# Second convolution of a graph network: who evicts the products, and where the edge lists are built

## The chip, the cores and the metric

One core of a Trainium2 chip runs the whole program. The metric is the device time of one execution in microseconds; the kernel before takes 4011.58 us in the median of three executions (4008.95 to 4017.34).

## What is computed

Four graph layers run one after the other on 50,000 nodes with 128 features each, every one behind a layer norm with ReLU and with a residual. The edges are 25,000 pairs, sorted by target. Cut to what matters:

```python
edge_index = jnp.stack([src, dst])
h = relu(layernorm(x));  x = x + L0(h)    # two graph convolutions
h = relu(layernorm(x));  x = x + L1(h)    # means over both edge directions
h = relu(layernorm(x));  x = x + L2(h)    # three isomorphism layers
h = relu(layernorm(x));  x = x + L3(h)    # attention with relation rows

def gcn_conv(x, W, b, src, dst, n):       # L0 does this twice, a relu behind each
    xw = x @ W
    deg = ones((n,)).at[dst].add(1.0);  dinv = rsqrt(deg)
    msg = xw[src] * (dinv[src] * dinv[dst])[:, None]
    out = segment_sum(msg, dst, num_segments=n)
    return out + xw * (dinv * dinv)[:, None] + b
```

## The kernel before

The nodes are cut into 49 blocks of 1024 (`STEPS`), each of two halves of 512 (`HG` = 4 groups of 128). `run_windows` (line 1852) writes out, for each engine, one straight program over six stages of 49 blocks: two convolutions, the means, three isomorphism layers (`Gin`). Every engine takes its instructions in the order written; between the engines there are counted semaphores (`Tick`), whose `wait(eng, n)` makes an engine wait until event n of that kind has happened. In the texts n is a block, q = 2n + h one of its halves, t a tile of 128 edges.

**What happens to a block of a convolution.** SyncE loads the block's own rows (`load_own`), GpSimd issues six indirect gathers of 128 rows each, three for a half (line 1997). A table row is already the node's value times `dinv`. TensorE (`gather_sum`, line 2003) transposes the own rows of a half into a PSUM bank and adds the gathered rows by products with 0/1 masks, which VectorE has built two blocks ahead (`build_masks`, line 2213). ScalarE copies the sum to SBUF (`flatten`, line 2127). Two halves later TensorE multiplies it by the weights (`product_of`, line 2088) into one of two banks. VectorE evicts that product (`post`, line 2279): four instructions a half, each 128 x 128 out of PSUM, times `dinv` of the row, plus the bias, into `node_y`.

In the first convolution ScalarE then applies ReLU and scale (`activated`, line 2175) and stores the next table. In the second, VectorE adds the residual (`residual`, line 2299, ReLU and the sum with x in one instruction, 1024 wide), takes the statistics of the norm (`statistics`, `aggregate`, `variance`); ScalarE takes the root and normalises (`roots`, `normalised`) two iterations later, and both the sum and the new table are stored.

**The lists by source.** The mean layer also needs sums over the reverse edges, so the edges have to be listed by their source. There are 196 tiles of 128 edges, and they are worked off beside the convolutions: `Conv(..., lists=3)` takes three tiles a block in the first convolution (147 tiles), `lists=1` one a block in the second (49). For tile t VectorE makes a 0/1 matrix (`choose`, two blocks ahead), TensorE adds it to running counts (`list_step`, line 2063: one product with the matrix of tile t - 1, one with that of t), VectorE reads the rank of each edge out of the counts (`rank_tile`, line 2233) and builds three small matrices (`place_tile`, line 2239, signal `chosen_at`), and TensorE adds three products to the lists. That last part is done inside the *next* tile's `list_step`, which therefore waits for `ranked` and `chosen_at` of tile t - 1.

**The order around the change.** In iteration n VectorE does: reciprocal of the root (second convolution), rank and place of the first tile, eviction of half 0 of block n - 1, second tile, eviction of half 1, third tile, shift, residual of block n - 1, masks and choices for block n + 2, statistics of block n - 1 (lines 2353 to 2387). TensorE does in half q = 2n: the gather sum of q, the list step of the first tile, the product of half q - 2, the list step of the second tile; in half 2n + 1: the gather sum, the list step of the third tile, the product of half 2n - 1 (lines 2106 to 2121). ScalarE does, for each half, `flatten`, and behind both the root and the normalisation of earlier blocks (lines 2190 to 2207); the mean layer's eviction (`mean_post`, line 2138) already runs on ScalarE there.

Of the kernel before, what the change touches and what calls it, by code (L numbers as in the profile page):

```python
# [8 lines left out]
ALU = mybir.AluOpType  # L9
ACT = mybir.ActivationFunctionType  # L10

P = 128
# [3 lines left out]
G = 8  # L16
# [4 lines left out]
HG = G // 2  # L21
# [16 lines left out]
DS = 4  # L38
# [49 lines left out]
def gnn_kernel(nc, x, src, dst, edge_type, a_W1, a_b1, a_W2, a_b2, m_W0, m_W1, m_W2,  # L88
# [10 lines left out]
    table_a, table_b = scratch("table_a", [NP, P]), scratch("table_b", [NP, P])  # L99
    xs = scratch("xs", [NP, P])  # L100
# [15 lines left out]
    with ctx:  # L116
# [30 lines left out]
        bias = sb("bias", [P, 7, P])  # L147
# [13 lines left out]
        dinv = sb("dinv", [P, COLS])  # L161
# [32 lines left out]
        chain = Chain(ctx.enter_context(nc.semaphore("dve_chain")))  # L194
# [39 lines left out]
        in_a, in_b, in_c, in_x, node_y, node_h = (sb("t_" + n, sh) for n in ("in_a", "in_b", "in_c", "in_x", "node_y", "node_h"))  # L234
# [3 lines left out]
        scale = sb("scale", [P, DS, 2, G])  # L238
# [758 lines left out]
        sp, pool, pe, act, dve, v = nc.sync, nc.gpsimd, nc.tensor, nc.scalar, nc.vector, nc.vector  # L997
# [504 lines left out]
        spread = tile_view(in_x, 1)  # L1502
# [314 lines left out]
        class Mean:  # L1817
            kind, gin, mean, lists = "mean", False, True, 0
# [4 lines left out]
        class Gin:  # L1823
            kind, gin, mean, lists = "gin", True, False, 0
# [27 lines left out]
        def run_windows(stages):  # L1852

            blocks = [(st, i) for st in stages for i in range(STEPS)]
# [27 lines left out]
            made = Tick([product], two)  # L1882
# [31 lines left out]
            def turned_half(q, m):  # L1914

                at = (3 * q + m) % 12
                return feat[at // 2][:, half(at % 2)]

            def before(tick, eng, q, back_by):

                if q - back_by >= 2 * base_of[q // 2]:
                    tick.wait(eng, q - back_by)

            with nc.Block() as block:
# [200 lines left out]
                @block.scalar  # L2125
                def _(act):
                    def flatten(q):
                        summed_.wait(act, q)
                        before(mixed_ if per_half[q].gin else made, act, q, 4)
                        nc.scalar.activation(flat_half(q), sum_bank(q)[:, :], ACT.Copy).then_inc(flat.of(q), 1)  # L2130

                    def flatten_all(q):
                        before(made, act, q, 4)
                        for m in range(3):
                            summed_.wait(act, q, 2 - m)
                            nc.scalar.activation(turned_half(q, m), sum_bank(q, m)[:, :], ACT.Copy).then_inc(flat.of(q), 1)  # L2136

                    def mean_post(q):
                        n, h = q // 2, q % 2
                        made.wait(act, q)  # L2140
                        if h == 0 and n >= DS:
                            put_y.wait(act, n - DS)
                            normed_.wait(act, n - DS)
                        for g in range(HG):
                            at = blocks[n][1] * G + h * HG + g
                            last = nc.scalar.activation(node_y[:, n % DS, h * HG + g, :], spread(made_bank(q), g), ACT.Relu,  # L2146
                                                        scale=rcount[:, at:at + 1])
                        last.then_inc(left.of(q), 1)

                    def hidden_relu(q):  # L2150
                        l = blocks[q // 2][0].l
                        mixed_.wait(act, q)
                        before(made, act, q, 4)
                        nc.scalar.activation(hidden_half(q), banks[4 + q % 2][:, :], ACT.Relu, bias=gin_bias[:, l:l + 1])\
                            .then_inc(hidden_.of(q), 1)

                    def roots(n):
                        var.wait(act, n)
                        nc.scalar.activation(scale[:, n % DS, 0, :], scale[:, n % DS, 0, :], ACT.Sqrt).then_inc(root.of(n), 1)

                    def normalised(n):
                        k = n % DS
                        put_h.wait(act, n - DS)
                        scale_.wait(act, n)
                        for g in range(G):
                            last = nc.scalar.activation(node_h[:, k, g, :], node_y[:, k, g, :], ACT.Relu,  # L2166
                                                        bias=scale[:, k, 1, g:g + 1], scale=scale[:, k, 0, g:g + 1])
                        last.then_inc(normed_.of(n), 1)

                    def store_h(n):  # L2170
                        st, i = blocks[n]
                        normed_.wait(act, n)
                        act.dma_start(rows(st.to, i), by_half_of(node_h[:, n % DS, :, :])).then_inc(put_h.of(n), 16)

                    def activated(n):
                        k, i = n % DS, blocks[n][1]
                        left.wait(act, 2 * n + 1)
                        put_h.wait(act, n - DS)
                        for g in range(G):
                            last = nc.scalar.activation(node_h[:, k, g, :], node_y[:, k, g, :], ACT.Relu,  # L2180
                                                        scale=dinv[:, i * G + g:i * G + g + 1])
                        last.then_inc(normed_.of(n), 1)

                    for s_, st in enumerate(stages):
                        lo, hi = STEPS * s_, STEPS * (s_ + 1)
                        lag = 3 if st.gin else 2
                        if s_:
                            made.wait(act, 2 * lo - 1)
                        normal = st.y_to is not None
                        for n in range(lo, hi + lag + 2):  # L2190
                            for h in range(2):
                                if n < hi:
                                    (flatten_all if st.mean else flatten)(2 * n + h)
                                if st.gin and lo <= n - 1 < hi:
                                    hidden_relu(2 * (n - 1) + h)
                                if st.mean and lo <= n - 1 < hi:
                                    mean_post(2 * (n - 1) + h)
                                if h == 0 and not (st.gin and not normal):
                                    done = n - lag - 2 if normal else n - 3
                                    if lo <= done < hi:  # L2200
                                        store_h(done)
                            if normal and lo <= n - lag < hi:
                                roots(n - lag)
                            if normal and lo <= n - lag - 1 < hi:
                                normalised(n - lag - 1)
                            if not normal and not st.gin and lo <= n - 2 < hi:
                                activated(n - 2)
                    for n in range(total - DS, total):
                        put_h.wait(act, n)

                @block.vector
                def _(dve):
# [86 lines left out]
                    def residual(n):  # L2299
                        st, k = blocks[n][0], n % DS  # L2300
                        x_got.wait(dve, n)
                        left.wait(dve, 2 * n + 1)
                        if not st.gin and not st.mean:
                            last = v.scalar_tensor_tensor(out=node_y[:, k], in0=node_y[:, k], scalar=0.0, in1=in_x[:, k],
                                                          op0=ALU.max, op1=ALU.add)
                        else:
                            last = v.tensor_tensor(node_y[:, k], node_y[:, k], in_x[:, k], ALU.add)  # L2307
                        last.then_inc(whole.of(n), 1)
# [41 lines left out]
                    for s_, st in enumerate(stages):  # L2350
                        lo, hi = STEPS * s_, STEPS * (s_ + 1)
                        lag = 2 if st.gin else 1
                        for n in range(lo, hi + lag + 2):
# [11 lines left out]
                                    weigh_own(n + 1)  # L2365
                            if steps:
                                list_tile(steps[0])
                            if lo <= b < hi and not st.mean:
                                post(b, (0,))
                            if len(steps) > 1:  # L2370
                                list_tile(steps[1])
                            if lo <= b < hi and not st.mean:
                                post(b, (1,))
                            if len(steps) > 2:
                                list_tile(steps[2])
# [437 lines left out]
            s.base = base  # L2813
        chain.base = chained
        with nc.Else():
            run_windows([Conv(W_A1, 0, table_a, table_b, lists=3), Conv(W_A2, 1, table_b, table_a, (x, 1), xs, lists=1),
                         Mean(table_a, table_b, (xs, 0), xs),
                         Gin(0, table_b, table_a), Gin(1, table_a, table_b), Gin(2, table_b, table_a, (xs, 0), xs)])
            run_attention()
# [23 lines left out]
```

## Time and profile before

| | before |
|---|---|
| median of 3 executions | 4011.58 us (4008.95 to 4017.34) |
| the profiled execution | 4011.61 us, its span 4009.5 us |
| busy, share of the span | PE 73%, PEld 61%, VectorE (DVE) 60%, ScalarE (ACT) 47%, GpSimd (POOL) 67% |
| mean granted TensorE clock | 0.906 |
| DMA | 799.95 MB, mean 200 GB/s |

The shares are means over very unlike stages: preparation up to 453 us, the two convolutions to about 1350, the means to about 2175, the isomorphism layers to about 3440, then the attention. So the profile is read by stage: busy time and clock of a stretch, then a timeline of one block, in which each row gives the start, the length, the instruction with its line, and in brackets how long the engine was idle before it and what ended the idle time. A granted clock of 1.0 is 2.4 GHz and of 0.5 it is 1.2 GHz.

### The profile page before, as it was taken

Reading aid. Unit: us, or ns where it says so; the run is one execution under the profiler, and the core shown is the slowest. Engines: PE = TensorE matmul, PEld = TensorE weight load, DVE = VectorE, ACT = ScalarE, POOL = GpSimd, SP = SyncE. Lnnn points to the kernel's source line nnn. Section 1 sums busy time; section 2 is a strip of 40 time slices with the busy share of each in tenths; the row PEclk is TensorE's granted clock in tenths of the full one; section 3 lists DMA queues with packets and bytes.
Section 4 is the critical chain, followed back from the end, with each engine's and each line's share of the span. In section 5 each row is a group of like instructions: output and inputs, shape, how many; then the busy total and the mean of one; then the engine's idle time right before and its main releaser. Section 6 shows DMA issues by size and latency. Waiting matters only on the chain. (4 is left out here: it accounts for less than half of the span.)

```text
span 4009.5 us, 65708 instructions
## 1 busy us (share of the span) xinstructions
PE 2917.9 (73%) x19190; PEld 2450.0 (61%) x19190; DVE 2402.5 (60%) x8708; ACT 1893.3 (47%) x4552; POOL 2680.0 (67%) x2656
## 2 busy tenths in 40 slices
PE   4600377776766477767766899889887998699997
PEld 1100266665555477667765777677776777477776
DVE  6857688887999644444443233323334777577777
ACT  5848443333555444555555333223333776444444
POOL 6755376646777477777775777677776777475550
PEclk9855699998999788888888999999998999899999
DMA  2369655557999555656554555545556999677774
GB/s 68 97 209 329 197 171 162 159 159 220 294 293 289 179 172 170 184 167 189 175 175 149 157 183 181 176 150 179 177 181 204 308 312 312 195 229 232 219 230 148
DMA packets 444473, 799.95 MB, mean 200 GB/s; under 512 B 69106, under 2 KB 111174, under 8 KB 444146
## 3 DMA queue, kind: packets, MB, share of 16 engines
q1 hardware_dynamic: 302658, 510.60, 39.6%
q0 software_dynamic: 86448, 182.61, 17.6%
q10 hardware_dynamic: 55040, 102.78, 6.7%
q8 instruction: 156, 2.56, 0.3%
q14 instruction: 171, 1.40, 0.1%
HBM read 498.86 MB, written 296.87 MB: 198 GB/s over the span
## 5 line engine op out<-in xcount | busy, mean ns | idle before, releaser
L1997 POOL DMA_INDIRECT t_in_a<-table_a,idx_w x882 | 919.6, 1043 | 397.6 <-issue 269.8
L1997 POOL DMA_INDIRECT t_in_a<-table_b,idx_w x882 | 928.1, 1052 | 369.1 <-issue 362.1
L2130 ACT ACTIVATE feat<-wide 128x512 f32<-128x512 f32 x490 | 290.6, 593 | 942.7 <-PE wide L2022 938.7
L2022 PE MATMUL wide<-t_in_c,t_in_a 128*128 128x172 f32 x2940 | 538.9, 321 | 215.4 <-DMA t_in_a<-table_b,idx_w 157.5
L2097 PEld LDWEIGHTS wide<-weights,feat 128*128 128x128 f32 x3920 | 512.2, 195 | 188.8 <-issue 182.7
L2022 PEld LDWEIGHTS wide<-t_in_c,t_in_a 128*128 128x128 f32 x2940 | 445.8, 195 | 241.2 <-DMA t_in_a<-table_b,idx_w 177.2
L2288 DVE TENSOR_TENSOR t_node_y<-wide,bias 128x512 f32<-128x512 f32 x294 | 200.8, 684 | 646.0 <-PE wide L2097 645.9
L2166 ACT ACTIVATE t_node_h<-t_node_y,scale 128x128 f32<-128x128 f32 x1176 | 468.4, 485 | 195.7 <-DVE scale L2339 194.2
L2097 PE MATMUL wide<-weights,feat 128*128 128x128 f32 x3920 | 528.7, 279 | 30.8 <-DVE t_node_y L2294 28.4
L2518 POOL DMA_INDIRECT t_in_a<-table_a,idx_w x294 | 288.4, 981 | 212.6 <-PE wide L2539 107.7
L2216 DVE TENSOR_TENSOR t_in_c<-span_w,loc_w 128x1032 f32<-128x1032 f32 x294 | 360.1, 1225 | 55.5 <-PE wide L2022 55.5
L2307 DVE TENSOR_TENSOR t_node_y<-t_node_y,t_in_x 128x1024 f32<-128x1024 f32 x98 | 120.4, 1228 | 444.5 <-ACT t_node_y L2146 442.0
L2016 PE MATMUL wide<-raw,t_in_b 128*128 128x128 f32 x2352 | 314.4, 277 | 2.9 <-issue 2.9
L2049 PE MATMUL wide<-t_in_c,t_in_a 128*128 128x172 f32 x588 | 140.5, 389 | 234.9 <-DMA t_in_a<-table_a,idx_w 228.8
L2016 PE MATMUL wide<-ident,t_in_b 128*128 128x128 f32 x784 | 120.3, 277 | 262.2 <-DVE t_in_c L2216 217.6
L2085 PE MATMUL wide<-feat,weights 128*128 128x512 f32 x588 | 308.0, 606 | 0.0
L2059 PE MATMUL wide<-weights,feat 128*128 128x128 f32 x2352 | 300.3, 288 | 0.0
L2059 PEld LDWEIGHTS wide<-weights,feat 128*128 128x128 f32 x2352 | 300.0, 206 | 0.0
L2016 PEld LDWEIGHTS wide<-raw,t_in_b 128*128 128x128 f32 x2352 | 291.4, 194 | 6.3 <-issue 6.3
L2136 ACT ACTIVATE feat<-wide 128x512 f32<-128x512 f32 x294 | 165.6, 602 | 272.6 <-PE wide L2049 268.7
L2049 PEld LDWEIGHTS wide<-t_in_c,t_in_a 128*128 128x128 f32 x588 | 113.9, 240 | 246.7 <-issue 229.1
L2294 DVE SCALAR_TENSOR_TENSOR t_node_y<-wide,dinv,bias 128x128 f32<-128x128 f32 x784 | 215.5, 342 | 75.5 <-PE wide L2097 75.5
(326 smaller groups left out, 5429.4 us busy)
## 6 DMA issues: line engine op xcount, KB each, us to landing
t_in_b<-table_a SPq DMA_DIRECT2D x196, 512.0 KB
t_in_b<-table_b SPq DMA_DIRECT2D x147, 512.0 KB
xs<-t_node_y SPq DMA_DIRECT2D x147, 512.0 KB
t_in_x<-xs SPq DMA_DIRECT2D x147, 512.0 KB
table_b<-t_node_h ACTq DMA_DIRECT2D x98, 512.0 KB
table_a<-t_node_h ACTq DMA_DIRECT2D x98, 512.0 KB
t_in_x<-in_x SPq DMA_DIRECT2D x194, 256.0 KB
table_a<-t_node_h SPq DMA_DIRECT2D x49, 512.0 KB
```

What stands on the lines that cost most here:

```text
L1997: pool.indirect_dma_start(out=got_rows[:, n % DS, h * WIN + j, :], out_offset=None, in_=st.table, in_offset=bass.IndirectOffsetOnAxis(ap=i ...
L2016: nc.tensor.matmul(spread(to, g), blocks_of[:, k, h * HG + g, :], turn_by, start=g == 0, stop=False, is_transpose=not st.gin, skip_group_c ...
L2022: last = nc.tensor.matmul(by_g[:, :, p0:p0 + WP], got_rows[:, k, h * WIN + j, :], window[:, n % MR, h * WIN + j, :].rearrange("p (g q) -> ...
L2049: last = nc.tensor.matmul(by_g[:, :, p0:p0 + WP], rows_of_[:, h * WIN + j, :], masks_of[:, h * WIN + j, :].rearrange("p (g q) -> p g q", g ...
L2059: last = nc.tensor.matmul(spread(made_bank(q), g), spread(turned_half(q, m), g), weights[:, w, :], start=m == 0, stop=m == 2)
L2085: nc.tensor.matmul(banks[4 + q % 2][:, :], weights[:, W_G1 + blocks[q // 2][0].l, :], flat_half(q), start=True, stop=True).then_inc(mixed_ ...
L2097: last = nc.tensor.matmul(spread(made_bank(q), g), spread(f, g), weights[:, w, :], start=True, stop=True)
L2130: nc.scalar.activation(flat_half(q), sum_bank(q)[:, :], ACT.Copy).then_inc(flat.of(q), 1)
L2166: last = nc.scalar.activation(node_h[:, k, g, :], node_y[:, k, g, :], ACT.Relu, bias=scale[:, k, 1, g:g + 1], scale=scale[:, k, 0, g:g + 1])
L2216: v.tensor_tensor(window[:, n % MR], span_w[:, :, :].to_broadcast([P, 2 * WIN, WC]), loc_w[:, 2 * WIN * i:2 * WIN * (i + 1), :].to_broadca ...
L2294: last = v.scalar_tensor_tensor(out=node_y[:, k, h * HG + g, :], in0=spread(made_bank(q), g), scalar=dinv[:, at:at + 1], in1=bias[:, st.b, :],
L2518: pool.indirect_dma_start(out=got_rows[:, n % DS, h * WIN + j, :], out_offset=None, in_=table_a, in_offset=bass.IndirectOffsetOnAxis(ap=id ...
```

## The change

In the second convolution (the one with a residual, `scaled_by_act`) ScalarE evicts the products: `Copy` with the scale `dinv` for each row, four instructions a half, in the place where the mean layer has its own eviction. Its waits for the buffer of four blocks back move with it. VectorE adds the bias to the whole block, 1024 wide, in one instruction just ahead of the residual, and waits for it to end. VectorE's `post` falls away in this stage. The eviction in the first convolution stays as it is.

The tiles of the lists are spread as 2 + 2 a block instead of 3 + 1: 98 tiles beside each convolution. In the first one the third tile of a block goes; in the second a second tile comes, between the two products of TensorE's iteration, and on VectorE behind the first.

```diff
+            def scaled_by_act(st):
+                return st.kind == "conv" and st.y_to is not None
...
+                    def conv_post(q):
+                        n, h = q // 2, q % 2
+                        made.wait(act, q)
+                        if h == 0 and n >= DS:
+                            put_y.wait(act, n - DS)
+                            normed_.wait(act, n - DS)
+                        for g in range(HG):
+                            at = blocks[n][1] * G + h * HG + g
+                            last = nc.scalar.activation(node_y[:, n % DS, h * HG + g, :], spread(made_bank(q), g), ACT.Copy,
+                                                        scale=dinv[:, at:at + 1])
+                        last.then_inc(left.of(q), 1)
...
+                                if scaled_by_act(st) and lo <= n - 1 < hi:
+                                    conv_post(2 * (n - 1) + h)
...
                         if not st.gin and not st.mean:
+                            chain.link(dve, v.tensor_tensor(node_y[:, k], node_y[:, k],
+                                                            bias[:, st.b:st.b + 1, :].to_broadcast([P, G, P]), ALU.add))
                             last = v.scalar_tensor_tensor(out=node_y[:, k], in0=node_y[:, k], scalar=0.0, in1=in_x[:, k],
                                                           op0=ALU.max, op1=ALU.add)
...
                                 list_tile(steps[0])
-                            if lo <= b < hi and not st.mean:
+                            if lo <= b < hi and not st.mean and not scaled_by_act(st):
                                 post(b, (0,))
                             if len(steps) > 1:
                                 list_tile(steps[1])
-                            if lo <= b < hi and not st.mean:
+                            if lo <= b < hi and not st.mean and not scaled_by_act(st):
                                 post(b, (1,))
...
-            run_windows([Conv(W_A1, 0, table_a, table_b, lists=3), Conv(W_A2, 1, table_b, table_a, (x, 1), xs, lists=1),
+            run_windows([Conv(W_A1, 0, table_a, table_b, lists=2), Conv(W_A2, 1, table_b, table_a, (x, 1), xs, lists=2),
```

## Rows read from the trace of the kernel before

**Rows 1.** Busy time by stretch: span, then PE, PEld, DVE, ACT, POOL, PEclk, DMA, GB/s

```profile
500.00:880.00 380.00, 299.11 (x2132) 232.37 (x2133) 310.88 (x1129) 147.79 (x420) 259.10 (x258) 1.00 0.52 162
1000.00:1320.00 320.00, 219.95 (x1530) 179.70 (x1529) 309.44 (x1311) 165.86 (x409) 250.21 (x230) 0.99 0.93 291
2190.00:2583.50 393.50, 347.58 (x2259) 295.36 (x2260) 115.53 (x137) 121.70 (x190) 304.04 (x294) 0.97 0.55 171
453.20:640.00 186.80, 147.18 (x1022) 114.45 (x1023) 147.18 (x539) 66.43 (x185) 141.93 (x145) 0.96 0.53 164
```

**Rows 2.** Timeline of VectorE in the first convolution: start, length, engine, line, instruction

```profile
604.94 0.76 DVE L2243 TENSOR_SCALAR same<-span,rank_of,pen 128x128 bf16<-128x128 f16 x3
...
609.45 1.12 DVE L2294 SCALAR_TENSOR_TENSOR t_node_y<-wide,dinv,bias 128x128 f32<-128x128 f32 x4 [1.54 <-PE wide L2097]
610.49 0.45 DVE L2235 CUSTOM_DVE_ANT_0 from_last<-wide,row_ids 128x294 f32<-128x294 f32 x1
...
611.68 1.22 DVE L2216 TENSOR_TENSOR t_in_c<-span_w,loc_w 128x1032 f32<-128x1032 f32 x1
...
613.94 0.76 DVE L2243 TENSOR_SCALAR same<-span,rank_of,pen 128x128 bf16<-128x128 f16 x3
```

**Rows 3.** Timeline of TensorE in the first convolution, one block and the end

```profile
605.76 0.55 PE L2077 MATMUL wide<-row_ids,same 128*128 128x294 bf16 x3 [0.37 <-DVE same L2243]
606.14 0.60 PE L2016 MATMUL wide<-ident,t_in_b 128*128 128x128 f32 x4
...
607.46 0.29 PE L2067 MATMUL wide<-row_ids,rest_b 128*128 128x294 bf16 x1
...
608.35 1.05 PE L2097 MATMUL wide<-weights,feat 128*128 128x128 f32 x8
...
901.94 1.13 PE L2097 MATMUL wide<-weights,feat 128*128 128x128 f32 x8 [0.42 <-DVE t_node_y L2294]
```

**Rows 4.** Timeline of VectorE in the second convolution, one block

```profile
1098.96 1.23 DVE L2304 SCALAR_TENSOR_TENSOR t_node_y<-t_node_y,t_in_x 128x1024 f32<-128x1024 f32 x1 [0.39 <-issue]
...
1101.24 0.33 DVE L2230 TENSOR_SCALAR row_ids<-span_h,pen 128x294 bf16<-128x294 f16 x1
1101.49 1.63 DVE L2314 BATCH_NORM_STATS2 stats<-t_node_y 128x6 f32<-128x128 f32 x8
...
1104.59 0.76 DVE L2243 TENSOR_SCALAR same<-span,rank_of,pen 128x128 bf16<-128x128 f16 x3
1105.26 2.15 DVE L2294 SCALAR_TENSOR_TENSOR t_node_y<-wide,dinv,bias 128x128 f32<-128x128 f32 x8
...
1107.53 1.27 DVE L2304 SCALAR_TENSOR_TENSOR t_node_y<-t_node_y,t_in_x 128x1024 f32<-128x1024 f32 x1
```

**Rows 5.** The residual's line: durations min, median, max in ns, first and last start

```profile
L2304 DVE SCALAR_TENSOR_TENSOR t_node_y<-t_node_y,t_in_x x49: 1224/1227/1277, 935.3 to 1346.4; 128x1024 f32<-128x1024 f32 x49
```

**Rows 6.** Timeline of GpSimd: first gather of either convolution

```profile
453.27 1.06 POOL L1997 DMA_INDIRECT t_in_a<-table_a,idx_w  x1 [80.22 <-DVE t_in_a L2345]
...
912.88 0.94 POOL L1997 DMA_INDIRECT t_in_a<-table_b,idx_w  x1 [45.22 <-issue]
```

**Rows 7.** Timeline in the mean stage: product, ScalarE's eviction of it, VectorE behind it

```profile
1639.65 2.84 PE L2059 MATMUL wide<-weights,feat 128*128 128x128 f32 x24
...
1642.52 1.14 ACT L2146 ACTIVATE t_node_y<-wide,rcount 128x128 f32<-128x128 f32 x4 [1.50 <-PE wide L2059]
...
1643.77 1.22 DVE L2307 TENSOR_TENSOR t_node_y<-t_node_y,t_in_x 128x1024 f32<-128x1024 f32 x1 [2.40 <-ACT t_node_y L2146]
```

**Rows 8.** Timeline of TensorE: first products after two long idle times

```profile
944.88 2.09 PE L2022 MATMUL wide<-t_in_c,t_in_a 128*128 128x172 f32 x6 [5.42 <-DMA t_in_a<-table_b,idx_w]
...
1625.44 2.06 PE L2049 MATMUL wide<-t_in_c,t_in_a 128*128 128x172 f32 x6 [7.24 <-DMA t_in_a<-table_a,idx_w]
```

**Rows 9.** Busy time by stretch, columns as in rows 1: where the clock comes back

```profile
948.00:952.00 4.00, 3.80 (x31) 3.56 (x30) 3.64 (x22) 0.69 (x2) 3.09 (x4) 0.97 0.89 311
1630.00:1632.00 2.00, 2.00 (x16) 2.00 (x15) 0.00 (x0) 0.00 (x0) 1.65 (x2) 0.78 0.24 61
```

## The prediction

> **What bounds the kernel now.** I read the granted-clock and busy rows by stage first, then the timelines of one block, then the edges of the stages. The changed code runs in two stages of 49 blocks each: the first convolution (from 453 to about 903 us) and the second (913 to about 1350 us). Everything behind 1360 us is untouched and only moves.
>
> In the first convolution VectorE is busy 311 of 380 us and TensorE 299; in the second VectorE is busy 309 of 320 us, the clock 0.99 and the DMA share 0.93. The third row is a stage that the change doesn't touch, a graph isomorphism layer, where VectorE has little to do and GpSimd issues its 294 gathers without a break: 393.5 us, 1.34 us for a gather, 8.0 us for a block of six [rows 1].
>
> In the first convolution one block takes 9.00 us (VectorE's place step of the first tile of a block starts at 604.94 and again at 613.94), and VectorE sits idle 1.54 us in each, waiting for TensorE [rows 2]. So no engine is full: it is a loop of two engines. VectorE places a tile (to 605.70), TensorE then does the three list products of that tile (605.76), the gather sum of the block's second half (606.14), a further tile's list step (607.46), and only then the product (608.35 to 609.40), for which VectorE waits (609.45) [rows 2, 3]. TensorE is in order, and the list steps stand between its products.
>
> In the second convolution there is one tile a block, nothing on TensorE in iteration n waits for VectorE's list work of iteration n, and VectorE runs almost without a gap: the residual starts at 1098.96 and again at 1107.53, 8.57 us apart [rows 4]. Over the stage it starts 49 times from 935.3 to 1346.4 us, 48 periods of 8.565 us [rows 5].
>
> **Part 1: one list tile less a block in the first convolution.** It takes away, per block, one rank and place on VectorE (610.49 to 611.68, 1.19 us), one choice (0.25 us, 1101.24 to 1101.49), and on TensorE the list step from 607.46 to 608.35 (0.89 us) [rows 2 to 4]. The loop was: from place start 604.94 to the second eviction at 609.45, 4.51 us, and from there to the next place start, 4.49 us. Without the third tile: 4.51 - 0.89 = 3.62 and 4.49 - 1.19 - 0.25 = 3.05, together 6.7 us. That is below the 8.0 us of the gather issues, and below the 7.7 us that they would take at the best rate of the first blocks (1.29 us for a gather, 145 of them in 186.8 us) [rows 1]. What is late next is GpSimd. Its gathers begin at 453.27; the next stage's begin at 912.88 [rows 6]. Issued without a break they end at 453.3 + 294 x 1.29 to 1.34 = 831 to 846. Behind the last gather I estimate 6.5 us to the last product: some 3 us to its landing, then a gather sum, a copy and two products, by the lengths in [rows 3]. From the last product's end (901.94 + 1.13) to the next stage's first gather it was 912.9 - 903.1 = 9.8 us [rows 3, 6]. So the second convolution begins at 847 to 862: **51 to 66 us earlier, taken as 56**.
>
> **Part 2: the second convolution's eviction.** Removed from VectorE: eight scaled evictions with the bias, from 1105.26 on, 2.1 us a block [rows 4]. Added: the bias add, 1024 wide, two SBUF operands. The nearest rows are the adds of the same shape, 1.22 to 1.27 us [rows 4, 7]; with the wait for its own end I take 1.32 (bounds 1.15, if it overlaps, and 1.40). ScalarE gets the eight evictions; four of the same shape and kind, out of PSUM with a scale for each partition, last 1.14 us in the mean stage. They start 0.03 us after TensorE's product ends (1642.49), and VectorE starts 0.11 us after them: 1.28 us from the product's end to VectorE's start [rows 7]. ScalarE is busy about half of the second convolution [rows 1], so its room is not the issue; what it does between (statistics' root and the normalisation, 3.4 us) fits in the new period. The buffer waits that move with the eviction (stored output and normalisation of four blocks back) were met long before. SyncE's queue takes the stored output behind the residual as now, with the next loads behind it; those are for blocks two ahead, and the residual is late by less than a block.
>
> **Part 3: a second list tile a block in the second convolution.** In VectorE's work: one rank and place (1.19) and one choice (0.25). By work alone VectorE has 8.57 - 2.1 + 1.32 + 1.44 = 9.3 us a block. But the order changes more than the work. The list step of the second tile, on TensorE, stands between the product of the first half and the gather sum of the second half, and waits until VectorE has ranked and placed the first tile of the same iteration. The product of the second half comes behind that. ScalarE's eviction waits for this product, and VectorE's residual waits for the eviction. Behind the residual in VectorE's queue stand masks, choices, statistics, and then the rank and place of the next block's first tile. That is a closed loop of one block, and it can't run ahead:
>
> - VectorE: bias add 1.32; residual start to end of place 1105.35 - 1098.96 = 6.39 [rows 4]; second choice 0.25. Sum 7.96.
> - TensorE and ScalarE: place end to the list products 0.06, these 0.38, the gather sum 606.14 to 607.46 = 1.32, the product 1.05 [rows 3]; eviction leg 1.28 [rows 7]. Sum 4.09.
>
> **12.05 us a block** at full clock, 48 x (12.05 - 8.565) = +167 us. The old order had no such loop, because VectorE evicted right behind its first list tile and TensorE's product of iteration n did not wait for that tile. What VectorE saves hides nothing: it idles 4.09 - 1.19 - 0.15 = 2.7 us a block.
>
> **The clock.** In that loop TensorE finishes its other half block about 1.6 us after the bias add starts and next gets a rank at 7.1: 5.5 us idle in each block. The trace has such idles. After one of 5.42 us the gather sum at 944.88 needs 2.09 us for its six products alone, where transposes and products together need 1.32 at full clock, and the clock is back at 2.4 GHz about 948.2 (948 to 952 reads 0.97), 3.3 us after work resumed. After one of 7.24 us the products at 1625.44 run at the 1.2 GHz level until about 1630.9 (0.78 for 1630 to 1632), 5.4 us [rows 8, 9]. The mean is 4.4 us; 0.8 of it passes while VectorE places, so 3.6 us of the path run at half rate and cost 1.8. Bounds: nothing, if the clock holds, and 2.6, if all of list products, gather sum and product (2.75) are slow. **13.8 us a block**: 48 x (13.8 - 8.565) = +251 us.
>
> The Trainium skill, "TensorE: Matmul & The Clock Gate" (HAM oscillation), tells of a kernel in which each wait between short bursts of matmuls cools the array, so that every burst starts cold. It speaks against this change, and the two rows above agree with it; leaving it out gives +167 in the place of +251.
>
> **Sum.** The profiled execution took 4011.6 us, the median of the three is 4011.58, so no correction: 4011.6 - 56 + 251 = **4207 us**.
>
> **Rivals.**
> 1. The clock holds, or falls in only some blocks: 12.05 to 13.0 a block, 4011.6 - 56 + 167 to 213 = 4123 to 4169. For it: the second convolution reads 0.99 now, although TensorE is busy only 220 of its 320 us [rows 1]. Against: there the idle lies in short pieces, and the forecast one is as long as that before 944.88 [rows 8].
> 2. Faster: VectorE's work alone sets the second convolution. Then a block takes 9.3 us, +35, and the time is 4011.6 - 56 + 35 = 3991. This holds if TensorE's second-half product does not have to wait for the list tile of the same iteration. It decides once that product ends before VectorE's list work does, some 3 us earlier than I have it. For it: VectorE was 97% busy [rows 1]. Against: the same order shows in the first convolution as 1.54 us of idle in each block [rows 2]. By the Trainium skill, "Perfetto Trace Analysis" (Identifying the Most-Contended Engine), one improves the engine with the highest occupancy, by which this rival would be the likeliest; a row that disagrees is the first convolution's, where no engine is over 82% and the loop sets the pace.
> 3. The first convolution gains nothing: if TensorE's clock falls there too, its leg of the loop doubles to about 6 us and with 3.05 the period is 9.0 as before. Then 4011.6 + 251 = 4263. Against: the untouched isomorphism stage, at the pace of the gathers, kept 0.97 [rows 1].
>
> **Chances.** Forecast, with 13.0 to 14.7 us a block (4011.6 - 56 + 213 to 294: 4169 to 4250): 0.64. Rival 1: 0.20. Rival 3: 0.05. Rival 2: 0.06. The rest, 0.05, goes half to more than 4263. The range reaches over rival 1 and the bounds of part 1: 4110 to 4263. Faster by over 0.2% (8 us, about what a measurement of this kernel can tell from no change): 0.06; within: 0.02; slower: 0.92.
>
> **What would show it.** The eviction rows move to ScalarE, four at about 1.14 us; a 1024-wide add stands before each residual. In the second convolution: residual starts 13.8 us apart (8.57: nothing happened; 9.3: rival 2; 12: rival 1); VectorE idle before the bias add, ended by ScalarE, 2.7 us at full clock and 4.5 with the fallen one; VectorE's share from 97% down to about two thirds; TensorE waiting 5 us for a rank in each block, the clock clearly under 0.99, gather sums' six products at about 2.1 us in many blocks; DMA share from 0.93 to about 0.6. In the first: blocks of 7.7 to 8.0 us, GpSimd without waits, the second convolution's first gather at about 857. It would be wrong if the bias add turned out several times dearer than the adds of its shape, if the pace of the second convolution did not follow VectorE's first list tile, or if the later stages took another time than now.

## The result and the profile after

The changed kernel takes 4209.46 us (median of 5, 4197.85 to 4213.36) against 4016.72 before (median of 5): ratio 1.0475, 95% interval 1.0459 to 1.049. Its profiled execution has a span of 4207.4 us, 197.9 more than before. The page of the changed kernel, busy time and granted clock:

```profile
PE 2979.4 (71%) x19190; PEld 2536.9 (60%) x19190; DVE 2365.0 (56%) x8365; ACT 1985.7 (47%) x4944; POOL 2649.2 (63%) x2656
...
PEclk9755799977777768888888899999998999899999
```

VectorE has become 37 us less busy and ScalarE 92 us busier, which is the direction that the edit intends, and the kernel is 198 us longer. The clock row has a new trough of 7 in the slices of the second convolution. By stretch (columns as in rows 1), first and second convolution of the changed kernel:

```profile
500.00:780.00 280.00, 224.66 (x1603) 191.78 (x1604) 212.83 (x734) 120.09 (x348) 215.99 (x211) 0.98 0.58 181
900.00:1500.00 600.00, 348.39 (x2018) 300.30 (x2018) 391.53 (x1496) 278.40 (x828) 254.95 (x267) 0.75 0.58 183
```

Against the second row of [rows 1]: VectorE 65% instead of 97%, the clock 0.75 instead of 0.99, the DMA share 0.58 instead of 0.93. Everything is less busy; nothing is full. The residual's line, which answers to [rows 5]:

```profile
L2323 DVE SCALAR_TENSOR_TENSOR t_node_y<-t_node_y,t_in_x x49: 1224/1225/1226, 890.2 to 1539.2; 128x1024 f32<-128x1024 f32 x49
```

48 periods in 649.0 us are **13.52 us a block**, against 8.565. One block on VectorE (timeline; answers to [rows 4]):

```profile
1102.33 0.76 DVE L2260 TENSOR_SCALAR same<-span,rank_of,pen 128x128 bf16<-128x128 f16 x3
...
1104.24 0.16 DVE L2358 SCALAR_TENSOR_TENSOR scale<-moments,scale 128x8 f32<-128x8 f32 x1
1108.70 1.23 DVE L2321 TENSOR_TENSOR t_node_y<-t_node_y,bias 128x1024 f32<-128x1024 f32 x1 [4.30 <-ACT t_node_y L2161]
1109.96 1.23 DVE L2323 SCALAR_TENSOR_TENSOR t_node_y<-t_node_y,t_in_x 128x1024 f32<-128x1024 f32 x1
...
1115.83 0.76 DVE L2260 TENSOR_SCALAR same<-span,rank_of,pen 128x128 bf16<-128x128 f16 x3
...
1122.28 1.23 DVE L2321 TENSOR_TENSOR t_node_y<-t_node_y,bias 128x1024 f32<-128x1024 f32 x1 [4.38 <-ACT t_node_y L2161]
```

The same block on TensorE:

```profile
1102.35 0.43 PE L2070 MATMUL wide<-row_ids,rest_b 128*128 128x294 bf16 x1 [5.93 <-DVE rank_of L2252]
...
1103.14 0.92 PE L2080 MATMUL wide<-row_ids,same 128*128 128x294 bf16 x3
1103.85 1.06 PE L2019 MATMUL wide<-ident,t_in_b 128*128 128x128 f32 x4
1104.70 1.83 PE L2025 MATMUL wide<-t_in_c,t_in_a 128*128 128x172 f32 x6
1106.37 1.05 PE L2100 MATMUL wide<-weights,feat 128*128 128x128 f32 x8
...
1109.20 1.05 PE L2100 MATMUL wide<-weights,feat 128*128 128x128 f32 x8
1115.85 0.42 PE L2070 MATMUL wide<-row_ids,rest_b 128*128 128x294 bf16 x1 [5.60 <-DVE rank_of L2252]
```

and ScalarE's eviction between them:

```profile
1107.46 1.14 ACT L2161 ACTIVATE t_node_y<-wide,dinv 128x128 f32<-128x128 f32 x4 [0.29 <-PE wide L2100]
```

Read in order of time this is the loop. VectorE ranks the block's first tile (to about 1102.3) and places it (1103.06); TensorE, idle for 5.93 us, takes the rank, the list products, the gather sum of the second half and the product (to 1107.42); ScalarE evicts 1107.46 to 1108.60; VectorE, idle for 4.30, adds the bias at 1108.70, and all its other work down to the next place (1116.59) comes behind that. Two engines wait for each other in turn. In the waits of the changed kernel from 900 to 1400 us these lines stand together:

```profile
PEld wide L2070 <- DVE rank_of L2252: 208.4, 36, 6.1
PE wide L2070 <- DVE rank_of L2252: 201.6, 36, 5.9
DVE t_node_y L2321 <- ACT t_node_y L2161: 166.3, 37, 5.1
```

Two waits are longer, ScalarE's for the gather sum (259.4 us) and GpSimd's for a buffer that the gather sum frees (216.1 us). Both end with TensorE's part of the loop, so they follow its pace; in experiment 3, without the loop, they are 10.7 and 33.4 us from 900 to 1300 us.

The first convolution got shorter. Last gather of it, first gather of the next stage (GpSimd), and between them TensorE's last product:

```profile
844.22 1.61 POOL L2000 DMA_INDIRECT t_in_a<-table_a,idx_w  x1 [0.30 <-issue]
864.88 0.94 POOL L2000 DMA_INDIRECT t_in_a<-table_b,idx_w  x1 [19.05 <-issue]
```

```profile
854.91 1.13 PE L2100 MATMUL wide<-weights,feat 128*128 128x128 f32 x8 [0.31 <-DVE t_node_y L2311]
```

The second convolution begins at 864.88 instead of 912.88 [rows 6]: 48.0 us earlier. (The first convolution itself is 50.4 us shorter; it began 2.4 us later, at 455.7.) So the difference adds up as -48.0, then 48 x (13.52 - 8.565) = +237.9, then +2.9 from the first gather to the first residual (25.3 us instead of 22.4): +192.8 of the 197.9. The first gather of the means stands 192.8 us later as well (1554.4 and 1361.6). The other 5 us lie in stages whose instructions are unchanged, and are less than the 15 us between executions of this kernel.

### The profile page after: what moved, and what is told of

Same layout as the page of the kernel before. It is cut to its first block and busy times, and to the rows that moved or that the text cites. A ratio compares the mean times of both kernels' runs of the same rounds, so it can differ in the third digit from the quotient of the medians.

```text
span 4207.4 us, 65757 instructions
## 1 busy us (share of the span) xinstructions
PE 2979.4 (71%) x19190; PEld 2536.9 (60%) x19190; DVE 2365.0 (56%) x8365; ACT 1985.7 (47%) x4944; POOL 2649.2 (63%) x2656
## 5 line engine op out<-in xcount | busy, mean ns | idle before, releaser
L2000 POOL DMA_INDIRECT t_in_a<-table_b,idx_w x882 | 891.0, 1010 | 588.8 <-issue 328.3
L2025 PE MATMUL wide<-t_in_c,t_in_a 128*128 128x172 f32 x2940 | 587.3, 341 | 247.5 <-DMA t_in_a<-table_b,idx_w 124.2
L2025 PEld LDWEIGHTS wide<-t_in_c,t_in_a 128*128 128x128 f32 x2940 | 485.8, 209 | 284.4 <-DMA t_in_a<-table_a,idx_w 146.3
L2100 PEld LDWEIGHTS wide<-weights,feat 128*128 128x128 f32 x3920 | 526.9, 199 | 149.3 <-issue 143.8
L2052 PE MATMUL wide<-t_in_c,t_in_a 128*128 128x172 f32 x588 | 142.1, 392 | 242.6 <-DMA t_in_a<-table_a,idx_w 236.4
L2019 PE MATMUL wide<-ident,t_in_b 128*128 128x128 f32 x784 | 140.5, 310 | 222.1 <-DVE t_in_c L2233 219.7
L2062 PEld LDWEIGHTS wide<-weights,feat 128*128 128x128 f32 x2352 | 294.0, 203 | 0.0
L2052 PEld LDWEIGHTS wide<-t_in_c,t_in_a 128*128 128x128 f32 x588 | 115.2, 243 | 254.8 <-issue 236.8
L2019 PEld LDWEIGHTS wide<-ident,t_in_b 128*128 128x128 f32 x784 | 113.6, 164 | 229.1 <-DMA t_in_b<-table_a 219.8
```

Of the source, the lines that this page charges most:

```text
L2000: pool.indirect_dma_start(out=got_rows[:, n % DS, h * WIN + j, :], out_offset=None, in_=st.table, in_offset=bass.IndirectOffsetOnAxis(ap=i ...
L2019: nc.tensor.matmul(spread(to, g), blocks_of[:, k, h * HG + g, :], turn_by, start=g == 0, stop=False, is_transpose=not st.gin, skip_group_c ...
L2025: last = nc.tensor.matmul(by_g[:, :, p0:p0 + WP], got_rows[:, k, h * WIN + j, :], window[:, n % MR, h * WIN + j, :].rearrange("p (g q) -> ...
L2052: last = nc.tensor.matmul(by_g[:, :, p0:p0 + WP], rows_of_[:, h * WIN + j, :], masks_of[:, h * WIN + j, :].rearrange("p (g q) -> p g q", g ...
L2062: last = nc.tensor.matmul(spread(made_bank(q), g), spread(turned_half(q, m), g), weights[:, w, :], start=m == 0, stop=m == 2)
L2100: last = nc.tensor.matmul(spread(made_bank(q), g), spread(f, g), weights[:, w, :], start=True, stop=True)
```

## Experiments

Two theories were tried first. A: the loop through the second tile's list step sets the pace. B: the price is the handover to ScalarE and the bias add, whatever the tiles. Each run was timed beside the kernel before on the same chip.

**1. The eviction alone**: the changed kernel with the old tile counts.

```diff
-            run_windows([Conv(..., lists=2), Conv(..., lists=2),
+            run_windows([Conv(..., lists=3), Conv(..., lists=1),
```

> The change without its second half: ScalarE evicts in the second convolution and VectorE adds the bias, but the list tiles stay at three and one a block. Theory A (the loop through the second tile's list step sets the pace): with one tile a block TensorE's product waits for no list work of its own iteration, so the loop is gone. VectorE's work falls to 9.2 - 1.4 = 7.8 us a block, the gathers want 8.0, so the residual starts about 8.0 us apart, the clock reads above 0.9, and the time is 4017 - 48 x 0.55 = about 3990 us. Rival B (the handover to ScalarE and the bias add on VectorE's path are the cost, whatever the tiles): the second convolution keeps at least 1.26 + 1.28 us a block over the 8.57 of before, so 4140 us or more.

Measured: 3976.6 us against 4021.0, ratio 0.9887 (0.9861 to 0.9913). Residual of that kernel, and its second convolution by stretch:

```profile
L2323 DVE SCALAR_TENSOR_TENSOR t_node_y<-t_node_y,t_in_x x49: 1224/1225/1227, 935.6 to 1307.0; 128x1024 f32<-128x1024 f32 x49
```

```profile
960.00:1280.00 320.00, 244.45 (x1708) 211.85 (x1709) 306.60 (x1151) 266.11 (x788) 243.79 (x251) 0.96 0.99 325
```

7.74 us a block: faster than before, so B falls. The same ScalarE eviction and the same bias add that stand on the long path of the changed kernel gain 0.83 us a block here. I had put the floor at 8.0 and was 13 us too high in the total; it runs at 7.74. VectorE is 96% busy there, the DMA share is 0.99, and GpSimd stops for almost nothing but the 0.3 us between two gathers; no run tells which of the three sets the 7.74.

**2. The tiles alone**: the kernel before with two tiles a block in either convolution, VectorE evicting (the same edit the other way round, `lists=2` twice).

> The change's other half alone: two list tiles a block in both convolutions, VectorE evicts as before. Theory A: the loop is there, shorter. VectorE from the second eviction to the end of the next place 7.9 us, TensorE from there to the end of the product 2.9 us: 10.75 us a block at full clock, with VectorE idle 0.6 us in each, ended by TensorE; first convolution 48 us shorter. That gives 4017 - 48 + 48 x 2.2 = about 4074 us, and up to 4130 if TensorE's idle of about 4 us a block cools its clock as well. Rival B: only VectorE's work counts, 8.57 + 1.44 = 10.0 us a block, no idle: 4038 us.

Measured: 4153.9 against 4021.0, ratio 1.0325 (1.03 to 1.035). Its residual, and the waits at the two ends of the loop (VectorE, then TensorE):

```profile
L2304 DVE SCALAR_TENSOR_TENSOR t_node_y<-t_node_y,t_in_x x49: 1224/1226/1228, 886.4 to 1483.7; 128x1024 f32<-128x1024 f32 x49
```

```profile
1111.60 1.13 DVE L2294 SCALAR_TENSOR_TENSOR t_node_y<-wide,dinv,bias 128x128 f32<-128x128 f32 x4 [3.09 <-PE wide L2097]
```

```profile
1105.56 0.43 PE L2067 MATMUL wide<-row_ids,rest_b 128*128 128x294 bf16 x1 [4.31 <-DVE rank_of L2235]
...
1109.64 1.92 PE L2097 MATMUL wide<-weights,feat 128*128 128x128 f32 x8
```

12.44 us a block. The tiles alone bring the loop. My upper figure, 4130, was too low: 12.44 is 1.7 more than my estimate of 10.75 for full clock. After 4.3 us of idle the whole TensorE leg can run at 1.2 GHz, the product with it: here its eight parts take 1.92 us, in the next three blocks 1.05, 1.43 and 1.87, and 1.05 at full clock. That the clock makes up all of the 1.7 is argued here; it is tested only in the changed kernel, below. The two halves measured apart are -44 and +133; together they are +193. Of the 104 us between, 92 have a reason: in the loop ScalarE's eviction lengthens the period by 13.52 - 12.44 = 1.08 us (52 us), and what it saves on VectorE (0.83 us a block, 40 us) is no longer worth anything. The other 12 are not explained; executions of one kernel lie up to 15 us apart.

**3. The changed kernel, one thing moved**: TensorE takes the second tile's list step behind the second half's product.

```diff
-                                elif len(steps) > 2:
-                                    list_step(steps[2])
...
-                            if len(steps) > 1 and q % 2 == 0:
-                                list_step(steps[1])
+                            if q % 2 == 1:
+                                for t in steps[1:]:
+                                    list_step(t)
```

> The changed kernel with one thing moved: in both convolutions TensorE does the second tile's list step behind the product of the second half instead of ahead of the gather sum of that half. No instruction is added or taken away. Theory A: the product no longer waits for the first tile's rank and place of the same iteration, VectorE is bound by its own 9.2 us of work a block, its idle before the bias add goes, the clock is back near 1.0: 4017 - 48 + 48 x 0.65 = about 4000 us, some 210 us faster than the changed kernel. Rival B: the same instructions on the same engines, so within 30 us of the changed kernel's 4209.

Measured: 3997.8 against 4021.0, ratio 0.995 (0.9932 to 0.9968). Its residual, its second convolution by stretch, and VectorE where the wait was:

```profile
L2322 DVE SCALAR_TENSOR_TENSOR t_node_y<-t_node_y,t_in_x x49: 1224/1225/1226, 891.8 to 1327.1; 128x1024 f32<-128x1024 f32 x49
```

```profile
900.00:1250.00 350.00, 269.17 (x1788) 234.69 (x1788) 335.72 (x1299) 248.10 (x726) 249.82 (x249) 0.89 0.86 274
```

```profile
1103.22 0.15 DVE L2357 SCALAR_TENSOR_TENSOR scale<-moments,scale 128x8 f32<-128x8 f32 x1
1103.29 1.21 DVE L2320 TENSOR_TENSOR t_node_y<-t_node_y,bias 128x1024 f32<-128x1024 f32 x1
```

9.07 us a block, and no idle before the bias add; VectorE is at 96%. So theory A held (about 4000 expected), and rival B, a time within 30 us of 4209, did not. The same instructions on the same engines, in another order on one of them, are 210 us faster. This settles the loop as the cause: it is gone once the product stands ahead of the list step. The gain is all in the second convolution (from the first to the last residual 435.3 us instead of 649.0). The first one, which has two tiles as well, does not gain by the same move: from its first gather to that of the second it takes 417.9 us, against 409.2 in the changed kernel.

**4. The bias add taken out** of the changed kernel (the result then lacks the bias of that convolution), to see whether an engine that idles 4.3 us a block has slack.

```diff
-                            chain.link(dve, v.tensor_tensor(node_y[:, k], node_y[:, k],
-                                                            bias[:, st.b:st.b + 1, :].to_broadcast([P, G, P]), ALU.add))
```

> The changed kernel without the bias add of the second convolution, so VectorE does 1.26 us less a block; the bias of that convolution is left out of the result. Theory A: although VectorE idles 4.3 us in each block, all of its work from the residual to the next place lies on the loop, so the period falls by the whole 1.26 us: 4209 - 48 x 1.26 = about 4149 us, and VectorE's idle stays as long as it was. Rival E (an engine with 4.3 us of idle a block has slack): 4209 us, and its idle grows by 1.26.

Measured: 4140.2 against 4011.5, ratio 1.0315 (1.0291 to 1.034). Residual, and one of VectorE's waits:

```profile
L2321 DVE SCALAR_TENSOR_TENSOR t_node_y<-t_node_y,t_in_x x49: 1224/1226/1228, 874.8 to 1471.2; 128x1024 f32<-128x1024 f32 x49
```

```profile
1114.24 1.23 DVE L2321 SCALAR_TENSOR_TENSOR t_node_y<-t_node_y,t_in_x 128x1024 f32<-128x1024 f32 x1 [5.22 <-ACT t_node_y L2161]
```

12.43 us a block, 1.10 less than with it, of the 1.26 that it takes there. VectorE's idle before this line is 222.0 us over 48 blocks, 4.63 a block, against 4.45 (213.8 us) with the bias add: it grew by 0.17, and not by 1.26 as rival E has it. VectorE's work is on the path in spite of its idle time.

**5. and 6. The clock.** Unneeded products of the identity fill TensorE's idle time: 16 a block, then 22.

```diff
                             if len(steps) > 1 and q % 2 == 0:
+                                if not st.mean and st.y_to is not None and q >= lo + 4:
+                                    for _ in range(16):
+                                        nc.tensor.matmul(banks[5][:, 3 * P:4 * P], ident[:, :], ident[:, :],
+                                                         start=False, stop=False, skip_group_check=True)
                                 list_step(steps[1])
```

> The changed kernel with work on TensorE that nobody needs: in each block of the second convolution 16 products of the 128 x 128 identity with itself, into columns of a bank that nobody reads, between the product of the first half and the second tile's list step, so in the idle time before the rank arrives. Theory C (the fallen clock is what makes 13.5 us of the loop's 12.0): they take 3.5 us of the 5.5 us idle, the clock stays near 1.0, the residual starts 12.0 us apart, 4209 - 48 x 1.5 = about 4137 us. If the clock falls all the same, 16 products at half rate last 7 us, longer than the idle time, and the kernel gets slower: 4250 us or more. Rival D (the difference lies in handovers between engines, not in the clock): a clock near 1.0 and still 13.5 us a block, 4209 us.

Measured with 16: 4193.8 against 4011.5, ratio 1.045 (1.0425 to 1.0475). TensorE and residual:

```profile
1109.15 3.74 PE L2126 MATMUL wide<-ident 128*128 128x128 f32 x32
1114.91 0.30 PE L2070 MATMUL wide<-row_ids,rest_b 128*128 128x294 bf16 x1 [2.02 <-DVE rank_of L2256]
...
1115.71 0.92 PE L2080 MATMUL wide<-row_ids,same 128*128 128x294 bf16 x3 [0.37 <-DVE same L2264]
...
1117.27 1.93 PE L2025 MATMUL wide<-t_in_c,t_in_a 128*128 128x172 f32 x6
```

```profile
L2327 DVE SCALAR_TENSOR_TENSOR t_node_y<-t_node_y,t_in_x x49: 1224/1225/1227, 879.1 to 1522.1; 128x1024 f32<-128x1024 f32 x49
```

None of the three expectations held. The idle time is only 2.02 us, and the clock falls nevertheless, now just behind it: the rank's product still takes 0.30 us, the list products and the gather sum are at 1.2 GHz. The granted clock reads 1.00 from 1108.0 to 1114.9, 0.99 to 1115.7 and 0.50 to 1119.0. The period is 13.40, almost as before, since the same piece of the path is slow. Taken alone this run could have been read for rival D, but its clock was not near 1.0 (0.88 from 900 to 1500 us), so it doesn't decide. Hence:

> As the run with 16 unneeded products a block, but with 22. With 16 the idle time before the rank was still 2.0 us, and the clock fell to 1.2 GHz right behind it, over the list products and the gather sum. 22 take 5.0 us and leave 0.6. Theory C (the fallen clock is the 1.5 us between the loop's 12.0 and the measured 13.5): now the clock reads 0.97 or more, the residual starts 12.0 us apart, 4209 - 48 x 1.5 = about 4137 us. Rival D (not the clock): clock near 1.0 and 13.4 us a block, 4194 us.

Measured with 22: 4122.8 against 4025.3, ratio 1.024 (1.0216 to 1.0265). TensorE, the stretch, the residual:

```profile
1101.27 5.08 PE L2126 MATMUL wide<-ident 128*128 128x128 f32 x44
1107.04 0.30 PE L2070 MATMUL wide<-norm,rest_b 128*128 128x294 bf16 x1 [0.69 <-DVE rank_of L2256]
...
1108.65 1.04 PE L2025 MATMUL wide<-t_in_c,t_in_a 128*128 128x172 f32 x6
```

```profile
900.00:1400.00 500.00, 454.98 (x3748) 424.88 (x3747) 367.87 (x1424) 264.56 (x787) 250.78 (x263) 1.00 0.67 210
```

```profile
L2327 DVE SCALAR_TENSOR_TENSOR t_node_y<-t_node_y,t_in_x x49: 1224/1224/1227, 885.1 to 1454.6; 128x1024 f32<-128x1024 f32 x49
```

A clock of 1.00 and 11.86 us a block: 22 unneeded products a block make the kernel 2% faster than without them (1.024 times the kernel before instead of 1.0475). From the start of the list products to that of the product it now takes 1.70 us (1107.83 to 1109.53), against 3.23 in the changed kernel (1103.14 to 1106.37). So theory C held and rival D did not: the loop at full clock is 11.9 us, and the fallen clock is the other 1.66.

**7. and 8. Versions that beat the kernel before.** The order of experiment 3 was put into the kernel before, once as it is and once with the eviction on ScalarE, with three and one tiles in both.

> The kernel before (three and one list tiles, VectorE evicts) with only TensorE's order changed: the list steps of the second and third tile behind the product of the second half. Theory A: the first convolution's 9.0 us fall to the gathers' 8.0 or a little under, as its VectorE work is 7.5; the second, which has one tile, stays at 8.57: 4021 - 55 = about 3966 us. Together with the eviction on ScalarE alone (3977) that makes up the 3923 of both. Rival B: no change, 4021 us.

Measured: 3952.8 against 4011.5, ratio 0.9859 (0.9829 to 0.9889). Its residual keeps 8.56 us (884.9 to 1295.9), and from the first gather of the first convolution to that of the second it takes 411.0 us (449.9 to 860.9) instead of 459.6. Its expectation was written when the time of experiment 8 was known.

> ScalarE evicts in the second convolution, list tiles three and one a block as in the kernel before, and on TensorE the list steps of the second and third tile stand behind the product of the second half. Theory A: the first convolution's loop of 9.0 us goes as well (VectorE's work there is 7.5 us), so both convolutions run at the gathers' 8.0 us a block: 4017 - 48 - 26 = about 3943 us, faster than both kernels. Rival B: the first convolution stays at 9.0 us a block because VectorE and TensorE are each about 80% busy there, and the second is no faster than 8.57: 4017 us or more.

Measured: **3922.7** against 4021.0, ratio 0.9766 (0.9743 to 0.979), the fastest version. By stretch, first and second convolution, and its residual:

```profile
500.00:800.00 300.00, 263.23 (x1959) 217.69 (x1958) 286.33 (x1036) 134.51 (x381) 229.85 (x231) 1.00 0.60 185
900.00:1200.00 300.00, 223.95 (x1582) 198.28 (x1582) 284.62 (x1084) 248.42 (x733) 229.30 (x233) 0.96 0.97 320
```

```profile
L2322 DVE SCALAR_TENSOR_TENSOR t_node_y<-t_node_y,t_in_x x49: 1224/1225/1227, 882.4 to 1254.4; 128x1024 f32<-128x1024 f32 x49
```

7.75 us a block in the second convolution and 404.9 us from first gather to first gather in the first (453.1 to 858.0). The order gives 59 us and the eviction 44; both give 98, so they add up within what executions differ by. Rival B failed in both runs.

## Why the prediction held, step by step

The forecast was 4207 us and 0.92 for slower; measured were 4209. The agreement is better than its terms, and to that extent it is luck: the first convolution's gain was 8 us too large, the second's loss 13 us too large, and 8 us that the sum does not have (2.9 to the first residual, 5 in the later stages) make up the rest.

- **The loop of one block** was right, and it carries the result. At full clock it was put at 12.05 us; experiment 6 shows 11.86. In the trace its parts are where the working had them: bias add to end of place 7.89 us (1108.70 to 1116.59; forecast 7.96), product's end to VectorE's start 1.28 (1107.42 to 1108.70; forecast 1.28 from the mean stage's rows).
- **The clock's price** was put at 1.8 us a block, from the mean of two idles in the trace of before; it is 13.52 - 11.86 = 1.66. Of the list products, the gather sum and the product the first two run slow and the third doesn't in the block shown (0.92, 1.06 and 1.83, then 1.05 us; with 22 fillers 0.55, 0.60 and 1.04, then 1.05). The Trainium skill, "TensorE: Matmul & The Clock Gate" (HAM oscillation), describes a kernel whose bursts of matmuls each start cold after a wait, and the 5.93 and 5.60 us idles with the slow products behind them agree with it. The term of the second convolution came to 238 us, forecast 251.
- **The first convolution's gain** was mis-sized: 51 to 66 us, taken as 56. Measured from first gather to first gather it is 50.4 us in this run, and 50.0 to 57.8 in the four other runs with the same first convolution (experiments 2, 4, 5 and 6); with a start 2.4 us later it enters the time as 48.0. GpSimd was the limit, as forecast, toward the slow end of the assumed pace (455.7 to 844.2, 1.33 us each). The tail was too short: from the end of the last gather to the last product's end it took 10.2 us (845.8 to 856.0), not 6.5. The gathered rows landed later than the 3 us allowed (TensorE, waiting for them, starts on them 4.2 us behind the gather's end, at 850.03), the last sums and products run partly at 1.2 GHz, and one product waits 0.31 us for VectorE. The clock reads 0.98 from 500 to 780 us.
- **Two slips of arithmetic** in the prediction change little: 294 gathers from 453.3 us on end at 833 to 847, not 831 to 846, and rival 2's sum, 8.57 - 2.1 + 1.32 + 1.44, is 9.2, not 9.3. Experiment 3 measured 9.07.
- **The bias add** takes 1.26 us to the start of the residual, inside the bounds (without it the period fell by 1.10), and **ScalarE's eviction** 1.14 for four, as its neighbour in the mean stage.
- **Rival 1** (the clock holds) is what the run with 22 fillers brings about: 11.86 us a block, where the rival had 12.05. That its time, 4123, equals the rival's lower end is chance, as the kernel before took 4025 us beside it. **Rival 2** named the condition under which the change would have been faster, a product that doesn't wait for its own iteration's list tile; experiment 3 made that condition true and measured 3998, where the rival said 3991. The rule of the Trainium skill behind that rival ("Perfetto Trace Analysis", Identifying the Most-Contended Engine: improve the engine with the highest occupancy) agrees with experiment 1, where VectorE was 97% busy and its relief gained 0.83 us a block; what undid it was the second edit, after which the limit is a loop, and no engine is over 65% busy. **Rival 3** did not occur.
- In the experiments' expectations the gathers' pace of 8.0 us a block, taken from the isomorphism stage, was too slow: 7.74 and 7.75 in two kernels. And the upper end for the tiles alone (4130, measured 4154) allowed for too little of the leg at the low clock.

## What to carry to other kernels

Before work is moved between two iterations of a software pipeline, follow each in-order engine once around: from the wait that the new instruction brings, through what is queued behind it, to the event that releases it in the next iteration. If that circle closes within one block, a block can't take less than its sum, and no engine's busy share shows it; the sign is two engines that each idle a fixed stretch in every block, waiting for one another. Here the cure was to move the waiting instructions behind the product that other engines need: 210 us for a few lines. It has to be tried stage by stage, as the first convolution with two tiles got no shorter by it.

## What was not expected of the hardware

Filling most of an idle time did not keep TensorE's clock up: after 3.7 us of unneeded products and 2.0 us of idle the clock still fell, and just over the products that were on the path, with nearly no gain (13.40 us a block against 13.52). With 22 products and 0.7 us of idle left it stayed at 2.4 GHz; nothing between the two was run. And with 16 products it fell behind the end of the idle time, not within it: the rank's product at 1114.91 ran in 0.30 us, the list products 0.8 us later in 0.92. Behind the longer idle of the changed kernel the rank's product is slow already (0.43 us at 1102.35).
